# Keys kept in two orders in a two-layer attention and expert kernel

## The edit

Before, both copies of the keys in KT had the same order ("woven": a head's values four elements apart), and the lower copy was made from the upper one by a DMA inside SBUF. In the new kernel the upper rows, which `max_unit` streams, hold k in the plain order (32 elements in a row) and the lower rows, whose slices `exp_unit` loads as weights, hold it woven. POOL writes a reordered form of k as well as of q (`reorder` in place of `unweave`; `parts2` has both), four kinds go through DRAM instead of three, and the upper and lower rows of KT are each loaded from there. In slots that have both, the small full-array products are now ahead of the weighted sums in TensorE's queue.

```diff
@@ -130,7 +130,7 @@
         xnT = [sb(f"xnT{p}", [P, S]) for p in range(2)]
         qs = [sb(f"qs{n}", [P, S]) for n in range(2)]
         parts = sb("parts", [P, 2, 3, S], BF16)
-        qparts = sb("qparts", [P, 3, S], BF16)
+        parts2 = sb("parts2", [P, 2, 3, S], BF16)
         QT = sb("QT", [P, RING, NJ * PAIR], BF16)
         KT = sb("KT", [P, RING, NJ * PAIR], BF16)
...
@@ -473,10 +474,10 @@
                 sp.dma_start(to, of).then_inc(w1_loaded, 16)
 
             def store_rows(K, kind):
-                of = (parts[:, 0], qparts, parts[:, 1])[kind]
-                sp.wait_ge(split_step, 11 * K + (4, 7, 11)[kind])
-                for at, a, b in (((0, 0, 3), (3, 0, 2), (5, 0, 1)), ((0, 0, 3), (3, 0, 2), (5, 0, 1)),
-                                 ((0, 0, 3), (3, 1, 3), (5, 2, 3)))[kind]:
+                side = kind % 2
+                sp.wait_ge(split_step, 14 * K + (4, 11, 7, 14)[kind])
+                of = (parts, parts2)[kind // 2][:, side]
+                for at, a, b in (((0, 0, 3), (3, 0, 2), (5, 0, 1)), ((0, 0, 3), (3, 1, 3), (5, 2, 3)))[side]:
                     sp.dma_start(qk_dram[K % 2, kind, at:at + b - a].rearrange("n p s -> p n s"),
                                  of[:, a:b, :]).then_inc(rows_stored[kind], 16)
...
@@ -484,26 +485,27 @@
                 sp.wait_ge(rows_stored[kind], 3 * 16 * (K + 1))
                 return qk_dram[K % 2, kind].rearrange("n (d j) s -> (n d) j s", d=HD)
 
-            def query_rows(pr):
+            def top_queries(pr):
                 if pr >= RING:
                     sp.wait_ge(ex_psum, 2 * NU * (pr - 2))
                 r, x0 = pr % RING, PAIR * (pr % 2)
                 of = spread(pr // 2, 0)
                 for c in range(2):
                     sp.dma_start(woven(QT, 0, NROW, r, c), of[:, :, x0 + P * c:x0 + P * c + P]).then_inc(top_loaded[2 * r + c], 16)
-                sp.dma_start(plain(QT, HALF, NMROW, r), spread(pr // 2, 1)[:, :, x0:x0 + PAIR]).then_inc(bottom_loaded[r], 16)
-
-            def key_rows(pr):
+
+            def top_keys(pr):
                 r, x0 = pr % RING, PAIR * (pr % 2)
-                of = spread(pr // 2, 2)
+                sp.dma_start(plain(KT, 0, NROW, r), spread(pr // 2, 1)[:, :, x0:x0 + PAIR]).then_inc(keys_loaded[r], 16)
+
+            def bottom_queries(pr):
+                r, x0 = pr % RING, PAIR * (pr % 2)
+                sp.dma_start(plain(QT, HALF, NMROW, r), spread(pr // 2, 2)[:, :, x0:x0 + PAIR]).then_inc(bottom_loaded[r], 16)
+
+            def bottom_keys(pr):
+                r, x0 = pr % RING, PAIR * (pr % 2)
+                of = spread(pr // 2, 3)
                 for c in range(2):
-                    sp.dma_start(woven(KT, 0, NROW, r, c), of[:, :, x0 + P * c:x0 + P * c + P]).then_inc(top_loaded[2 * r + c], 16)
-
-            def key_copy(pr):
-                r = pr % RING
-                for c in range(2):
-                    sp.wait_ge(top_loaded[2 * r + c], 2 * 16 * (pr // RING + 1))
-                sp.dma_start(KT[HALF:NMROW, r, :], KT[0:NROW, r, :]).then_inc(bottom_loaded[r], 16)
+                    sp.dma_start(woven(KT, HALF, NMROW, r, c), of[:, :, x0 + P * c:x0 + P * c + P]).then_inc(bottom_loaded[r], 16)
 
             def zero_rows(n):
                 if n == 0:
@@ -524,22 +526,25 @@
                 if 0 <= k + 1 < B:
                     if l == 29:
                         store_rows(k + 1, 0)
-                    if l == 32:
+                    if l == 34:
+                        store_rows(k + 1, 2)
+                    if l == 37:
+                        top_queries(2 * k + 2)
+                        bottom_queries(2 * k + 2)
+                    if l == 40:
                         store_rows(k + 1, 1)
-                    if l == 37:
-                        query_rows(2 * k + 2)
-                    if l == 41:
-                        store_rows(k + 1, 2)
-                    if l == 44:
-                        key_rows(2 * k + 2)
-                    if l == 48:
-                        key_copy(2 * k + 2)
+                    if l == 43:
+                        top_keys(2 * k + 2)
+                    if l == 45:
+                        store_rows(k + 1, 3)
+                    if l == 49:
+                        bottom_keys(2 * k + 2)
                     if l == 59:
-                        query_rows(2 * k + 3)
-                        key_rows(2 * k + 3)
+                        top_queries(2 * k + 3)
+                        top_keys(2 * k + 3)
+                        bottom_queries(2 * k + 3)
+                        bottom_keys(2 * k + 3)
                 if 0 <= k < B:
-                    if l == 2:
-                        key_copy(2 * k + 1)
                     if l in (13, 61):
                         zero_rows(2 * k + l // 61)
             sp.wait_ge(ms_emptied, filled("back", B - 1))
...
@@ -708,10 +712,14 @@
                     pool.wait_ge(split_step, n)
                     pool.tensor_tensor(lo, f[:, :], m, ALU.subtract).then_inc(split_step, 1)
 
-            def unweave(K, part):
-                pool.wait_ge(split_step, 11 * K + 4)
-                pool.tensor_copy(qparts[:, part, :].rearrange("p (t h s) -> p t h s", t=TPB, h=NH),
-                                 parts[:, 0, part, :].rearrange("p (t s h) -> p t h s", t=TPB, h=NH)).then_inc(split_step, 1)
+            def reorder(K, side, part):
+                pool.wait_ge(split_step, 14 * K + 7 * side + 4)
+                if K and part == 0:
+                    pool.wait_ge(rows_stored[2 + side], 3 * 16 * K)
+                woven_to, woven_of = (("p (t h s) -> p t h s", "p (t s h) -> p t h s"),
+                                      ("p (t s h) -> p t h s", "p (t h s) -> p t h s"))[side]
+                pool.tensor_copy(parts2[:, side, part, :].rearrange(woven_to, t=TPB, h=NH),
+                                 parts[:, side, part, :].rearrange(woven_of, t=TPB, h=NH)).then_inc(split_step, 1)
 
             def split_max(t):
                 nm = nmax[t % 2]
...
@@ -793,9 +801,11 @@
                 if nxt and l in (24, 25, 26, 27):
                     split(k + 1, 0, (24, 25, 26, 27).index(l))
                 if nxt and l in (29, 30, 31):
-                    unweave(k + 1, l - 29)
+                    reorder(k + 1, 0, l - 29)
                 if nxt and l in (34, 35, 37, 39):
                     split(k + 1, 1, (34, 35, 37, 39).index(l))
+                if nxt and l in (42, 43, 44):
+                    reorder(k + 1, 1, l - 42)
                 if G == -WIN + 50:
                     layer1_constants()
                 if 0 <= k + 2 < B and l == 56:
@@ -925,17 +935,20 @@
             def max_unit(n):
                 t, u = divmod(n, NU)
                 h, c = divmod(u, NC)
+                x0 = P * (t % 2) + BLK * h
                 if u == 0:
-                    pe.wait_ge(top_loaded[t % (2 * RING)], 2 * 16 * (t // (2 * RING) + 1))
+                    pe.wait_ge(top_loaded[t % (2 * RING)], 16 * (t // (2 * RING) + 1))
+                    pe.wait_ge(keys_loaded[t // 2 % RING], 16 * (t // 2 // RING + 1))
                 wait(pe, mx_done, n - 1)
-                pe.matmul(MX[n % 2][:, :], head(QT, 0, NROW, t, h)[:, P * c:P * c + P], head(KT, 0, NROW, t, h),
+                pe.matmul(MX[n % 2][:, :], head(QT, 0, NROW, t, h)[:, P * c:P * c + P],
+                          plain(KT, 0, NROW, t // 2 % RING)[:, :, x0:x0 + BLK],
                           start=True, stop=True).then_inc(mx_psum, 1)
 
             def exp_unit(n):
                 t, u = divmod(n, NU)
                 c, h = divmod(u, NH)
                 if n % (2 * NU) == 0:
-                    pe.wait_ge(bottom_loaded[t // 2 % RING], 2 * 16 * (t // 2 // RING + 1))
+                    pe.wait_ge(bottom_loaded[t // 2 % RING], 3 * 16 * (t // 2 // RING + 1))
                 if u == 0:
                     pe.wait_ge(nm_rows, NH * 16 * (t + 1))
                 wait(pe, e_ready, n - 1)
@@ -993,8 +1006,6 @@
                     exp_unit(G - LAGX)
                 if now and l in LXP:
                     expert(k, LXP.index(l))
-                if (G - LAGV) % NH == 0 and 0 <= (G - LAGV) // NH < NC * TILES:
-                    weighted((G - LAGV) // NH)
                 t = TPB * k + l // NU - 1
                 if l % NU == 3 and 0 <= t < TILES:
                     wait(pe, ms_emptied, filled("nm", t) - 1)
@@ -1053,6 +1064,8 @@
                     for c in range(TPB):
                         mm = pe.transpose(MS[0:NE0 + 2, P * c:P * c + P], g18[:, c, :], ident[:, :])
                     mm.then_inc(ms_filled, 1)
+                if (G - LAGV) % NH == 0 and 0 <= (G - LAGV) // NH < NC * TILES:
+                    weighted((G - LAGV) // NH)
 
 
             XN, LG_PS = (MA, AV), (MB, FF)
@@ -1346,10 +1359,12 @@
                 for side, what, at in ((0, "q", 24), (1, "k", 28)):
                     if nxt and l == at:
                         act.wait_ge(ms_filled, filled(what, k + 1))
```

(20 more changed lines are left out.)

## The computation

```python
def _L0_attn_ref(x, Wqkv, bqkv, Wo, bo):
    HEADS = 16
    B, S, D = x.shape            # 8, 512, 128
    hd = D // HEADS              # 8
    qkv = (x @ Wqkv.T + bqkv).reshape(B, HEADS, S, 3 * hd)
    q, k, v = jnp.split(qkv, 3, axis=-1)
    scores = jnp.einsum('bhsd,bhtd->bhst', q, k) * (1.0 / math.sqrt(hd))
    attn = jax.nn.softmax(scores, axis=-1)
    vals = jnp.einsum('bhst,bhtd->bhsd', attn, v).reshape(B, S, D)
    return vals @ Wo.T + bo
...
x = x + attention(norm(x)) * silu(gated_experts(norm(x)))      # layer 0, 16 experts of 128x128
x = x + recurrent(norm(x)) * silu(switch_moe(norm(x)))         # layer 1
```

## Where the time went without the edit

| | before |
|---|---|
| median of 3 runs | 1118.75 us |
| the profiled execution: its time, its span | 1118.37 us, 1116.6 us |
| mean granted TensorE clock | 0.896 of full |
| PE busy (share of the span) | 896.0 us (80%) |
| DVE busy | 669.5 us (60%) |
| ACT busy | 543.2 us (49%) |
| POOL busy | 522.1 us (47%) |
| DMA bytes, packets | 129.16 MB, 180845 |
| longest chain of waits, share of PE, DVE, issue, DMA | 59%, 17%, 10%, 6% |

### Profiler output for the unedited kernel

One profiled execution on the slowest core, in us unless ns is written; L12 is line 12 of the kernel. 1 busy time (PEld: TensorE's weight loads), 2 busy tenths in 40 slices (PEclk: granted clock), 3 DMA queues, 4 the chain that ended last, 5 costly groups with the idle time before them and its releaser, 6 DMA issues.

```text
span 1116.6 us, 18364 instructions
## 1 busy us (share of the span) xinstructions
PE 896.0 (80%) x6570; PEld 423.2 (38%) x6570; DVE 669.5 (60%) x1245; ACT 543.2 (49%) x1043; POOL 522.1 (47%) x637
## 2 busy tenths in 40 slices
PE   1289899998998999999999998593487555898991
PEld 1033233232332332332332321471255344777781
DVE  5556566666656667565666660549889925344337
ACT  1205455554555556555555554343265553566452
POOL 2548347364563575473644420277337663122232
PEclk9999799999899999998999985576788966899996
DMA  6696727737548267278276200100000287788332
GB/s 190 141 181 166 141 66 178 156 114 168 90 142 176 74 162 159 70 167 163 90 169 117 77 10 1 10 1 1 0 1 0 76 237 175 205 238 229 117 95 75
DMA packets 180845, 129.16 MB, mean 116 GB/s; under 512 B 72969, under 2 KB 167074, under 8 KB 179874
## 3 DMA queue, kind: packets, MB, share of 16 engines
q1 hardware_dynamic: 169250, 90.16, 36.4%
q10 hardware_dynamic: 9472, 33.82, 10.1%
q0 software_dynamic: 2048, 4.21, 1.0%
HBM read 91.50 MB, written 29.98 MB: 109 GB/s over the span
## 4 chain that ended last, share of the span: by engine, by line
PE 59%; DVE 17%; issue 10%; DMA 6%; POOL 4%; ACT 2%; SPq 1%; DVEq 0%; ACTq 0%; POOLq 0%
PE MX L931 16%; PE AV L968 11%; PE FF L958 7%; DMA Tt<-k_scratch 4%; PE EX L943 3%; POOL xs_scratch L889 3%; PE MA L959 3%; DVE U L1837 2%; PE MX L1217 2%; DVE nmax L1613 2%; DVE OT L1619 1%; PE MB L1022 1%; PE MX L1279 1%; PE MX L1116 1%; PE MB L977 1%
## 5 line engine op out<-in xcount | busy, mean ns | idle before, releaser
L1613 DVE TENSOR_REDUCE nmax<-MX 128x1 f32<-128x512 f32 x512 | 336.5, 684 | 230.9 <-PE MX L931 227.6
L1331 ACT ACTIVATE E<-EX 128x512 f32<-128x512 f32 x512 | 290.1, 598 | 263.2 <-PE EX L943 262.4
L931 PE MATMUL MX<-KT,QT 48*128 48x512 bf16 x512 | 285.7, 619 | 37.4 <-DVE nmax L1613 23.0
L943 PE MATMUL EX<-QT,KT 51*128 51x512 bf16 x512 | 189.8, 418 | 11.9 <-issue 9.7
L743 POOL TENSOR_TENSOR xg<-xg,xnT 128x512 f32<-128x512 f32 x128 | 162.4, 1277 | 13.0 <-DMA xg<-gate_scratch 13.0
L968 PE MATMUL AV<-E,vp 128*32 128x512 f32 x1024 | 149.3, 657 | 0.7 <-ACT E L1331 0.7
L958 PE MATMUL FF<-xg,w_r 64*128 64x512 f32 x256 | 134.1, 603 | 3.5 <-POOL xg L743 3.5
L959 PE MATMUL MA<-xg,w_r 64*128 64x512 f32 x256 | 132.7, 598 | 0.0
L931 PEld LDWEIGHTS MX<-KT,QT 48*128 48x128 bf16 x512 | 47.4, 114 | 189.3 <-DVE nmax L1613 130.7
L774 POOL TENSOR_TENSOR vals<-OT,rden 128x128 f32<-128x128 f32 x32 | 13.0, 405 | 219.3 <-DVE rden L1621 219.3
L1116 PE MATMUL MX<-w_cv,hR 128*128 128x256 f32 x192 | 54.8, 427 | 39.4 <-DVE vgb L1833 39.3
(11 more groups left out here) (287 smaller groups left out, 1450.5 us busy)
## 6 DMA issues: line engine op xcount, KB each, us to landing
xg<-gate_scratch ACTq DMA_DIRECT2D x64, 512.0 KB, 4.5
Tt<-k_scratch SPq DMA_DIRECT2D x16, 1024.0 KB, 7.2
eab<-ea_scratch SPq DMA_DIRECT2D x16, 512.0 KB
qk_scratch<-parts SPq DMA_DIRECT2D x16, 384.0 KB, 4.5
QT<-qk_scratch SPq DMA_DIRECT2D x32, 192.0 KB, 5.8
QT<-qk_scratch SPq DMA_DIRECT2D x16, 384.0 KB, 7.8
KT<-qk_scratch SPq DMA_DIRECT2D x32, 192.0 KB, 5.4
KT<-KT SPq DMA_DIRECT2D x16, 384.0 KB, 4.3
```

What stands on the lines that cost most here:

```text
L931: pe.matmul(MX[n % 2][:, :], head(QT, 0, NROW, t, h)[:, P * c:P * c + P], head(KT, 0, NROW, t, h), start=True, stop=True).then_inc(mx_psum, 1)
L943: pe.matmul(EX[n % 2][:, :], head(KT, HALF, AROW, t, h)[:, P * c:P * c + P], plain(QT, HALF, AROW, t // 2 % RING)[:, :, x0:x0 + BLK], star ...
L1331: act.activation(E[:, a % 2, h, :], EX[n % 2][:, :], ACT.Exp, scale=float(HD) ** -0.5).then_inc(e_ready, 1)
L1613: dve.tensor_reduce(nmax[t % 2][:, :, :].rearrange("p h c -> p (h c)")[:, u:u + 1], MX[G % 2][:, :], AX.X, ALU.max, negate=True).then_inc( ...
```

## On the chip

Run time went up by 1.4%.

The changed kernel took 1134.18 us (median of 4 runs, 1128.73 to 1137.01) where the kernel before took 1117.29 us: a ratio of 1.0137 by all runs, 95% interval 1.0093 to 1.018 (the two medians alone give 1.015). It is slower by 1.4%.

The account below looks back on a forecast made before the run. The prediction took TensorE to set the pace in the first layer's attention; of at most 108 us saved, a quarter to a third would be lost, gaining about 75 us and giving 1045 us, range 1012 to 1090.

Parts of the forecast that it names:

- The matmul: First layer's attention: MX, given operands 32 in a row like EX's, falls from 619 ns to about 408 ns.
- the account of what survives of the gain: First layer's attention: a quarter to a third of the 108 us is lost, leaving a gain of about 75 us.
- 0.21 us less for each of 512 tiles, 108 us at most: MX in the first layer's attention: 0.21 us less streaming per tile, real TensorE time, 108 us at most over 512 tiles.
- neither the new bound on average: Slots needing about 1.0 us of TensorE: DVE's reduction takes 684 ns and ACT's exponential 598 ns, so neither bounds on average.
- The crowded SyncE queue: Slots 29 to 52: 26 or so issues need an estimated 23 us, about what 23 slots last; the maxima's rows queue behind.
- Moving the small matmuls ahead of the weighted sums is worth a few us at most: TensorE's queue, slots having both: small matmuls ahead of the weighted sums gain a few us at most.
- POOL's three more reorderings and the added transfers: Each batch: three more POOL reorderings in the stretch holding both splits, and three more SyncE stores, 2.65 us to issue three.
- The strongest way to be slower: Crowded SyncE and POOL deliver maxima and gated inputs late, 17 us in each of eight batches, ending near 1145 us; slower 0.05.

## Review

### Why the prediction was wrong

I predicted 1045 us, in 1012 to 1090, with 0.92 on faster. The kernel took 1134.18 us and was 1.4% slower. The outcome has two causes, which together outweigh the gain, and neither is the matmul. The step that failed is the account of what survives of the gain: a quarter to a third of 108 us was to be lost in crowded stretches and the reordering of TensorE's work was to help. In slots, 7.15 us a batch was gained and 11.63 us lost.

**The matmul: right.** The prediction read from the rows that MX, with keys at a stride of four elements, took 619 ns and EX, with operands 32 in a row, 408 ns, and said that MX would fall to about 408 ns. It fell to 422 ns. With the stride alone put back in the changed kernel, MX took 619 ns and the kernel 1158.66 us instead of 1134.18 us, so the new order of the keys is worth 24.5 us in this surrounding, with some 8 us of doubt (the two ratios to the kernel before are 1.0379, 1.0318 to 1.044, and 1.0137, 1.0093 to 1.018). The Trainium skill, "SBUF — State Buffer", section "Door 1: The DMA port swizzle", says that SBUF lines are 16 bytes, that two accesses to a line run at full bandwidth, and that bfloat16 can be strided by up to eight elements for free. By that rule a stride of four, 8 bytes, would cost nothing; the measured 619 against 422 ns differs from it and decides.

**"0.21 us less for each of 512 tiles, 108 us at most", of which two thirds to three quarters survive: the term that was sized wrongly.** By slot (one tile of scores for each; 64 to a batch of the input, eight batches), the changed kernel gains 7.15 us a batch in all the slots that shrank, 57 us in eight batches, against 13.5 us a batch of streaming. The mean of 1.21 us a slot and the 95% of busy TensorE hid what the slots are made of. Slots with an expert shrank by up to 0.47 us (slots 5, 37, 49), more than one matmul, down to 1.30 us a pair, which is DVE's time for two reductions in a row. Slots with the weighted sums shrank by 0.17 to 0.23 us (slots 7, 19, 35, 51). And 29 of the 64 slots did not change by more than 0.02 us. In just these 29 the next reduction followed within 0.05 us of DVE's last work already in the kernel before: most took 0.61 us from one reduction's start to the next's, and others have further work of DVE's in them, such as match_replace in slot 30 and the residual rows in 44. The prediction said that DVE's reduction and ACT's exponential were neither the new bound on average; slot by slot DVE already was the bound in nearly half of them. The seven full batches are not all there is to gain, though: the last batch, which has no loads for a next one, went from 71.11 to 60.07 us, and with the new order of TensorE's work alone it went to 70.00 us.

**The crowded SyncE queue: named, priced far too low.** The prediction counted 26 issues for 23 slots, an estimated 23 us, and warned that the maxima's rows queue behind them, and took a quarter to a third of the gain as the loss there. The loss was 7.35 us a batch in slots 58 and 59 alone, more than all of the gain. And it is not the time of issuing: in the batch shown above 26 issues took 20.4 us of the 33.4 us from 413.31 to 446.68, and SyncE waited in between. The rows of the third tile's maxima are issued only after the loads of the lower keys, which wait for a store to land (28.5 us in six waits), and then they land behind these loads. TensorE, which executes in order, stood 5.6 to 8.7 us ahead of that tile's first EX in each of seven batches, against 2.4 us at most in the kernel before. That these loads ahead of the maxima make the stall is shown by one run: with the lower keys loaded four slots later slots 58 and 59 were 1.50 us shorter than in the kernel before and the kernel took 1109.55 us, though half of the stall turned up at the next tile. With the maxima issued on ACT's queue, in a kernel with the weighted sums first, slots 58 and 59 were 1.20 us shorter, but there the lower keys had landed ahead of the maxima, so the run doesn't tell the order of the queue from busy DMA engines, and where other transfers were under way the maxima took up to 7.5 us to land on ACT's queue too. In the changed kernel's trace, in the batch shown, 3.9 us went by ahead of the issue, which is the queue, and 6.4 us between the last issue and the landing, where the order of the queue and busy DMA engines aren't told apart. The part of the slots' length is shown as well: with the old stride, so that slots were long enough, slots 58 and 59 were only 0.28 us longer. What the prediction missed is that the gain and the stall are one thing: six slots lie between the maxima's transfer and their use, and whoever shortens the slots shortens the time of a transfer that has no slack.

**"Moving the small matmuls ahead of the weighted sums is worth a few us at most": wrong in sign and in size.** That part of the change alone, in the kernel before, took it from 1115.41 to 1140.66 us (2.2% slower). Undone in the changed kernel, it took 1134.18 to 1117.38 us, no slower than the kernel before (1.0008, 0.9973 to 1.0043). The small products wait for other engines, for POOL's attention values at slot 31 (1.16 us in the trace) and for ACT's copies at slot 15. The weighted sums are ready, and with them first they cover the wait. The waits are the smaller part: 1.6 us a batch with the order alone, where slots 15, 31 and 47 grew by 3.75 us. The rest came in batches where the granted clock was 0.50 in these slots, as it was in none of six batches of the kernel before: slot 47 took 1.51 us at full clock and 2.66 to 2.79 us at half.

**POOL's three more reorderings and the added transfers: not separated.** POOL's busy time rose by 26 us. The changed kernel with the old stride differs from the kernel with the order alone by all added transfers and reorderings. It took 1158.66 us against 1140.66 us, so they cost about 18 us together at the old length of a slot, with some 10 us of doubt by the two intervals; the two profiled executions, of which the first was the shortest of its kernel at 1147.59 us, differ by only 0.8 us a batch in the slot table. No wait of TensorE for POOL's reorderings shows, but POOL's share of the longest chain of waits rose from 4% to 10%. In the stretch before slot 31 that chain runs through gated inputs, the parts of q and the attention values, all work that was there before, and not through the added reorderings of k.

**The strongest way to be slower** was said to be late maxima and late gated inputs, 17 us a batch, ending near 1145 us. It was the right mechanism as far as the maxima go, at a chance of 0.05, and the time came out 11 us from it. The gated inputs' part is smaller: ACT waited for the store of the gates, 7.4 us in four waits, with the exponentials behind it, and slot 55 grew by 1.54 us a batch. In the batch shown the longest chain runs through that store (4.46 us to its landing at 442.15) to ACT and the next EX; no run took it away, so it stays argued.

The main cause, then: the changed kernel is slower because SyncE's queue delivers one tile's maxima so late that TensorE stands still for 5.6 to 8.7 us in seven of eight batches (24.6 us of the time came off when the loads ahead of them were moved) and because the new order of TensorE's queue exposes waits that the weighted sums had covered, and with them stretches at half clock (16.8 us came off when it was undone). With either repair alone the kernel is as fast as before or a little faster. Both together weren't tried with the transfers left to SyncE, so what the fast matmul is worth without a stall stays an estimate: 7.15 us a batch by the shorter slots, some 57 us in the whole, and up to 80 us if every batch gained what the last one did beyond the order of the work (70.00 to 60.07 us).

### What to carry to other kernels

In a kernel whose engines all walk one list of slots, the distance between a transfer and its use is counted in slots but needed in microseconds: before a change makes the slots shorter, look for the in-order queue whose last issue before a use has the least slack, since the whole gain can turn up as one wait there. Size a gain by the slots in which the shortened instruction is last, not by the mean slot and the busy share. In an in-order queue, put the work that is ready ahead of the work that may wait.

### What the runs showed of the hardware

A bfloat16 moving operand of 512 columns read at a stride of four elements took 619 ns, one read 32 elements in a row 422 ns, with everything else left alone. What half clock costs depends on the slot. After the stall at 446 us the granted clock was 0.50 to 0.60 in three windows of 5 us. Slot 59 took 2.80 us in such a stretch against 1.43 to 1.55 us in the batches of the kernel before that had full clock there, and slot 63 2.41 against 1.54 us, but slots 60 and 61 took 1.52 us and 0.54 to 0.55 us at either clock, with DVE busy without a break.

The time to issue a transfer depends on what is already in the queue: SyncE took 1.27 us for two loads of the lower keys in one place and 4.40 us for the same two loads of the next pair, behind four others. So does the time to land: the four transfers of 3 KB with a tile's maxima landed 1.2 us after the last issue with no loads ahead, and 4.3 to 8.5 us after it behind two loads of keys. On ACT's queue they landed 1.1 to 1.2 us after it when these loads had landed, up to 5.2 us after it when other transfers of SyncE's were under way, and up to 7.5 us when one of ACT's own, of 512 KB, was too.
